# Norm statistics made where tiles are made, two norms in one pass, the residual stored and added by tile, input in four loads, latents stage written out

### What does this kernel compute?

```python
x = x + gat(layernorm(x), adj, ...)          # graph attention, 3327 x 3327
x = x + ffn0(layernorm(x)[None], ...)[0]     # below
x = x + gcn(layernorm(x), adj, W, b)         # dis * adj * dis @ x @ W.T + b
x = x + moe(layernorm(x)[None], ...)[0]      # 32 experts, top 2, capacity

def ffn0(h):                                 # latent attention, then 16 + 1 experts
    x = rmsnorm(h, w_in_norm)
    c_q, ckv_kr = x @ w_dq, x @ w_dkv        # latents of 128 each, and a rope part
    qcr = rmsnorm(c_q, w_qnorm) @ w_uq       # 8 heads x (64 + 32)
    kv = rmsnorm(c_kv, w_kvnorm) @ w_ukv     # 8 heads x (64 + 64)
    # rope on the 32-wide parts, softmax attention over all rows, 8 heads
    x = o @ w_o + h
    y = rmsnorm(x, w_post_norm)
    return shared_swiglu(y) + routed_top4_swiglu(y) + x
```

### What does the change do?

`load_inputs` loads X by four transfers and does not wait for them; the first norm waits for each part as it comes to it. `gat`, `attend`, `experts_dense` and `conv_aggregate` run `bn_stats` on each tile after they have added to it, into a kept `core.stats`, and `latent_down` does so for the latents; the norms behind them take those. `normalise_twice` does the layer norm and the RMS norm of the second layer in one pass: the second root comes from the first variance. `gat` stores each tile of X from GpSimd as it is done (`spill` is gone), and `experts_dense` loads and adds two tiles of it in each chunk (`add_back` is gone). `latent_up` is written out without loops, its rope tables are loaded before the norms, it has five accumulators in place of four, takes the low part one unit later, and does the value tiles among the units.

```diff
 def load_inputs(core, A):
-            sp.dma_start(core.X[:, :, :], A["x"].rearrange("(t p) c -> p t c", p=P)).then_inc(x_loaded, 16)
-            sp.wait_ge(x_loaded, 16)
+            for n, (a, b) in enumerate(X_PARTS):      # (0, 7), (7, 14), (14, 20), (20, 26)
+                sp.dma_start(core.X[:, a:b, :], ...[:, a:b, :]).then_inc(core.x_loaded[n], 16)
 def normalise(...):
-                        dve.bn_stats(stats[:, at, g * 6:g * 6 + 6], src[:, at, g * W:(g + 1) * W]).then_inc(stats_done, 1)
-            dve.wait_ge(stats_done, T * groups)
+            if not ready:
+                for (a, b), loaded in parts:
+                    dve.wait_ge(loaded, 16)
+                    for t in range(a, b):
+                        dve.bn_stats(stats[:, t, :], src[:, t, :]).then_inc(stats_done, 1)
+                dve.wait_ge(stats_done, T)
+def normalise_twice(core, tag, X, T_out, eps, rms_eps, weight):
+            for n in range(PAIRS):                                        # VectorE
+                for q in range(2):
+                    t = n * 2 + q
+                    dve.tensor_scalar(X[:, t, :], X[:, t, :], mv[:, t, 0:1], rstd[:, t:t + 1], ALU.subtract, ALU.mult).then_inc(centred, 1)
+                if n > 1:
+                    store(n - 2)                                          # half of T_out
...
+            for n in range(PAIRS):                                        # ScalarE
...
+                    act.activation(slot[n % 2][:, q, :], X[:, t, :], ACT.Copy, scale=rrms[:, t:t + 1]).then_inc(staged, 1)
+                if n > 0:
+                    store(n - 1)                                          # the other half
 def gat(...):
+        @block.gpsimd
+        def _(pool):
+            with pool.Fori(0, T) as t:
+                pool.wait_ge(added, t + 3)
+                pool.dma_start(x_dram[:, bass.ds(t, 1), :], core.X[:, bass.ds(t, 1), :]).then_inc(spilled, 16)
+            pool.wait_ge(spilled, 16 * T)
+                    if g == 2 and not (isinstance(t, int) and t == 0):
+                        count(t - 1)                                      # bn_stats of tile t - 1
 def latent_down(...):
+        @block.vector
+            for t in range(T):
+                dve.wait_ge(kept, t + 3)
+                for g in range(2):
+                    dve.bn_stats(stats[:, t, g * 6:g * 6 + 6], C[:, t, g * LAT:(g + 1) * LAT]).then_inc(counted, 1)
 def latent_up(...):
-            load(cs[:, 0, :], A["rope"][0])
-            load(cs[:, 1, :], A["rope"][1])
-            with pe.Fori(0, NCH) as c:
-                    pe.wait_ge(lo_done, c * NU + (u + 1))
...
-            for t in range(T):
-                pe.wait_ge(v_kept, t + 1)
-                pe.matmul(pv[t % 2][:, :], CT[:, 1, t * P:(t + 1) * P], wv[:, :, :], start=True, stop=True).then_inc(v_prod, 1)
+            for k in range(NK):                                           # 88 units
+                if k >= PAS:
+                    pe.wait_ge(lo_done, k - PAS + 1)
+                if kind[1] == "r" and ropes(k):
+                    pe.wait_ge(roped, 3 * ropes(k))
...
+                if k in V_AT:
+                    t = V_AT[k]
+                    if t >= 2:
+                        pe.wait_ge(v_kept, t - 1)
+                    pe.matmul(pv[t % 2][:, :], CT[:, 1, t * P:(t + 1) * P], wv[:, :, :], start=True, stop=True).then_inc(v_prod, 1)
 def attend(...):
+            def count(c, q):
+                at = bass.ds(tiles(0, c, q), 1)
+                dve.wait_ge(o_added, (HEADS - 1) * T + tiles(0, c, q) + 2)
+                dve.bn_stats(core.stats[:, at, :], H[:, at, :]).then_inc(counted, 1)
 def experts_dense(...):
+                    if e == 8:
+                        both = bass.ds(c * 2, 2)
+                        dve.wait_ge(back_loaded, c * 16 + 16)
+                        dve.tensor_tensor(H[:, both, :], H[:, both, :], back[:, :, :], ALU.add).then_inc(back_added, 1)
                 dve.wait_ge(y_done, c * ALL + (ALL + 2))
+                dve.wait_ge(back_added, c + 2)
                 for q in range(2):
                     at = bass.ds(c * 2 + q, 1)
                     done = dve.tensor_tensor(H[:, at, :], H[:, at, :], y[q], ALU.add)
                 done.then_inc(added, 1)
+                dve.wait_ge(added, c + 2)
+                for q in range(2):
+                    at = bass.ds(c * 2 + q, 1)
+                    dve.bn_stats(core.stats[:, at, :], H[:, at, :]).then_inc(counted, 1)
 def conv_aggregate(...):
                     add(i * 2 + s, s)
+                    count(i * 2 + s)
```

More of the change, by code:

```diff
@@ L83, in load_inputs @@
     core.ident = core.keep("ident", [P, P])
-    x_loaded, ident_zero, ident_set = core.sem("x_loaded"), core.sem("ident_zero"), core.sem("ident_set")
+    core.stats = core.keep("stats", [P, T, 6])
+    core.x_loaded = [core.sem(f"x_loaded{n}") for n in range(len(X_PARTS))]
+    ident_zero, ident_set = core.sem("ident_zero"), core.sem("ident_set")
     with Stage(core) as st:
@@ L212, in _, with store @@
             act.wait_ge(stored, PAIRS + 2)
+def normalise_twice(core, tag, X, T_out, eps, rms_eps, weight):
+    PAIRS = T // 2
+    mv_done = core.sem(tag + "_mv_done")
+    step = core.sem(tag + "_step")
+    root_done = core.sem(tag + "_root_done")
+    centred = core.sem(tag + "_centred")
+    staged = core.sem(tag + "_staged")
+    turned = core.sem(tag + "_turned")
+    stored = [core.sem(f"{tag}_stored{k}") for k in range(KD)]
+    with Stage(core) as st:
+        mv = st.sb(tag + "_mv", [P, T, 2])
+        var = st.sb(tag + "_var", [P, T])
+        square = st.sb(tag + "_square", [P, T])
+        root = st.sb(tag + "_root", [P, T])
+        rstd = st.sb(tag + "_rstd", [P, T])
+        var2 = st.sb(tag + "_var2", [P, T])
+        root2 = st.sb(tag + "_root2", [P, T])
+        rrms = st.sb(tag + "_rrms", [P, T])
+        slot = [st.sb(f"{tag}_slot{s}", [P, 2, D]) for s in range(2)]
+        turn = [[st.ps(f"{tag}_turn{s}_{k}", [P, 4, P]) for k in range(KD)] for s in range(2)]
+        block = st.block()
+        @block.vector
+        def _(dve):
+            for t in range(T):
+                done = dve.bn_aggr(mv[:, t, :], core.stats[:, t, :])
+            done.then_inc(mv_done, 1)
+            dve.wait_ge(mv_done, 1)
+            dve.tensor_scalar(var[:, :], mv[:, :, 1], eps, None, ALU.add).then_inc(step, 1)
+            dve.wait_ge(root_done, 1)
+            dve.reciprocal(rstd[:, :], root[:, :]).then_inc(step, 1)
+            dve.wait_ge(step, 2)
+            dve.tensor_tensor(square[:, :], rstd[:, :], rstd[:, :], ALU.mult).then_inc(step, 1)
+            dve.wait_ge(step, 3)
+            dve.tensor_tensor(var2[:, :], mv[:, :, 1], square[:, :], ALU.mult).then_inc(step, 1)
+            dve.wait_ge(step, 4)
+            dve.tensor_scalar(var2[:, :], var2[:, :], rms_eps, None, ALU.add).then_inc(step, 1)
+            dve.wait_ge(root_done, 2)
+            dve.reciprocal(rrms[:, :], root2[:, :]).then_inc(step, 1)
+            dve.wait_ge(step, 6)
+            def store(n):
+                dve.wait_ge(turned, n + 1)
+                dve.tensor_scalar(T_out[:, 1, n * 2 * P:(n + 1) * 2 * P], turn[n % 2][1][:, 0:2, :].rearrange("p q c -> p (q c)"),
+                                  weight[:, 1:2], None, ALU.mult).then_inc(stored[1], 1)
+            for n in range(PAIRS):
[4 more added lines that the diff above has]
+                    store(n - 2)
+            store(PAIRS - 2)
+            store(PAIRS - 1)
+            dve.wait_ge(stored[1], PAIRS)
+        @block.tensor
+        def _(pe):
+            for n in range(PAIRS):
+                pe.wait_ge(staged, 2 * n + 2)
+                if n > 1:
+                    pe.wait_ge(stored[0], n - 1)
+                    pe.wait_ge(stored[1], n - 1)
+                for q in range(2):
+                    for k in range(KD):
+                        done = pe.transpose(turn[n % 2][k][:, q, :], slot[n % 2][:, q, k * P:(k + 1) * P], core.ident[:, :])
+                done.then_inc(turned, 1)
+        @block.scalar
+        def _(act):
+            act.wait_ge(step, 1)
+            act.activation(root[:, :], var[:, :], ACT.Sqrt).then_inc(root_done, 1)
+            act.wait_ge(step, 5)
+            act.activation(root2[:, :], var2[:, :], ACT.Sqrt).then_inc(root_done, 1)
+            act.wait_ge(step, 6)
+            def store(n):
+                act.wait_ge(turned, n + 1)
+                act.activation(T_out[:, 0, n * 2 * P:(n + 1) * 2 * P], turn[n % 2][0][:, 0:2, :].rearrange("p q c -> p (q c)"),
+                               ACT.Copy, scale=weight[:, 0:1]).then_inc(stored[0], 1)
+            for n in range(PAIRS):
+                if n > 1:
+                    act.wait_ge(turned, n - 1)
+                for q in range(2):
+                    t = n * 2 + q
+                    act.wait_ge(centred, t + 1)
+                    act.activation(slot[n % 2][:, q, :], X[:, t, :], ACT.Copy, scale=rrms[:, t:t + 1]).then_inc(staged, 1)
+                if n > 0:
```

(152 more changed lines are left out.)

90 lines of the change are left out of this document (52 added, 38 removed).

### Where does the old version spend its time?

How to read it: one execution, slowest core, us unless ns; L and a number is a source line. 1 busy time by engine, 2 the same in 40 slices (tenths; PEclk the granted TensorE clock), 3 DMA queues, 4 the chain that set the end, 5 groups by cost and what they waited for, 6 DMA issues and landing times. The chain is left out here.

```text
span 4397.1 us, 68659 instructions
## 1 busy us (share of the span) xinstructions
PE 3738.3 (85%) x20052; PEld 2778.3 (63%) x20052; DVE 2588.3 (59%) x4544; ACT 1672.8 (38%) x2699; POOL 1124.5 (26%) x1018
## 2 busy tenths in 40 slices
PE   4999657689999999999999999995699985993381
PEld 3888532256666666666666666663699984992371
DVE  4787536477767676776767677434433345444264
ACT  2777333114343434343434443442433332320250
POOL 0000000013343333343434333440233321002315
PEclk8999879669999999999999999996899997995695
DMA  2323027610010101001010100000311122533474
GB/s 103 109 109 123 33 84 258 156 37 6 6 41 5 41 6 41 6 4 42 4 43 4 40 6 6 3 0 2 105 52 57 52 72 84 182 144 100 138 216 115
DMA packets 166159, 289.43 MB, mean 66 GB/s; under 512 B 47155, under 2 KB 143781, under 8 KB 156914
## 3 DMA queue, kind: packets, MB, share of 16 engines
q1 hardware_dynamic: 155148, 256.98, 18.7%
q0 software_dynamic: 10864, 30.67, 2.2%
HBM read 214.88 MB, written 72.97 MB: 65 GB/s over the span
## 5 line engine op out<-in xcount | busy, mean ns | idle before, releaser
L1152 ACT ACTIVATE at_P<-at_S 128x512 f32<-128x512 f32 x1352 | 808.7, 598 | 922.4 <-PE at_S L1199 792.9
L1039 DVE TENSOR_REDUCE at_part<-at_T 128x512 f32 (+1 forms) x1092 | 745.6, 690 | 407.3 <-PE at_T L1176 405.4
L1024 POOL TENSOR_TENSOR at_even<-at_even,at_P 128x512 f32<-128x512 f32 x568 | 732.3, 1289 | 810.8 <-ACT at_P L1152 804.7
L1214 PE MATMUL at_UR<-at_P,at_V 128*64 128x512 f32 x2496 | 598.9, 596 | 0.0
L1199 PE MATMUL at_S<-at_Qhi,at_Khi 98*128 (+1 forms) x1248 | 523.8, 420 | 1.5 <-ACT at_P L1152 1.4
L1199 PE MATMUL at_S<-at_Qlo,at_Khi 98*128 (+1 forms) x1248 | 488.8, 392 | 0.0
L1199 PE MATMUL at_S<-at_Qhi,at_Klo 98*128 (+1 forms) x1248 | 488.0, 391 | 0.0
L1176 PE MATMUL at_T<-at_Khi,at_Qhi 98*128 (+1 forms) x1092 | 425.3, 400 | 0.0
L1052 DVE TENSOR_TENSOR at_odd<-at_odd,at_P 128x512 f32<-128x512 f32 x560 | 404.7, 723 | 27.6 <-ACT at_P L1152 7.4
L1021 POOL TENSOR_TENSOR at_even<-at_P 128x512 f32<-128x512 f32 x56 | 72.1, 1287 | 1363.1 <-ACT at_P L1152 994.9
L1214 PEld LDWEIGHTS at_UR<-at_P,at_V 128*64 128x64 f32 x2496 | 182.6, 137 | 357.4 <-issue 331.8
(11 more groups left out here) (311 smaller groups left out, 6902.3 us busy)
## 6 DMA issues: line engine op xcount, KB each, us to landing
ga_adj<-in_adj_dram SPq DMA_DIRECT2D x26, 1664.0 KB, 6.8
ca_adj<-in_adjT_dram SPq DMA_DIRECT2D x26, 1664.0 KB
ed_rows<-combine SPq DMA_DIRECT2D x52, 512.0 KB, 3.7
es_w<-in_L_ffn_W_dram SPq DMA_DIRECT2D x64, 256.0 KB
qc<-lu_hilo SPq DMA_DIRECT2D x32, 416.0 KB, 3.1
kc<-lu_hilo SPq DMA_DIRECT2D x32, 416.0 KB, 3.2
slots_in<-rt_zero POOLq DMA_DIRECT2D x11, 768.0 KB, 14.0
es_x<-slots_in SPq DMA_DIRECT2D x32, 264.0 KB
```

The source lines that it names most:

```text
L1024: pool.tensor_tensor(even[:, :], even[:, :], Pr[slot_p(kind, j)][:, :], ALU.add).then_inc(even_sum, 1)
L1039: dve.tensor_reduce(part[:, at, n:n + 1].rearrange("p a t -> p (a t)"), Tp[slot][:, :], AX.X, ALU.max).then_inc(top_part, 1)
L1152: act.activation(Pr[slot_p(kind, j)][:, :], Sp[slot_s(kind, j)][:, :], ACT.Exp, scale=SCALE).then_inc(expd, 1)
L1214: done = pe.matmul(Up[half * UP:(half + 1) * UP, :], V[b][:, j, :], Pr[slot_p(kind, j)][:, :], start=(j < 2), stop=(j >= T - 2))
```

### What were the times without the change?

| what | value |
|---|---|
| the profiled execution's own time | 4398.72 us |
| its span | 4397.1 us |
| TensorE busy | 3738.3 us (85%) |
| VectorE busy | 2588.3 us (59%) |
| ScalarE busy | 1672.8 us (38%) |
| GpSimd busy | 1124.5 us (26%) |
| load of X issued, first statistics | 0.95 us, 15.91 us |
| first statistics, last `ga_XT` store of the first norm | 15.91 us, 41.8 us |
| second norm pair (`ln_la`, `rms_la`): first statistics, last slot | 507.08 us, 555.9 us |
| statistics of `rms_latent` | 587.31 us to 597.84 us |
| `latent_up`: first load issued, first matmul, last unit split, last value tile | 618.89, 637.63, 775.6, 805.45 us |
| matmul busy in it: units, values | 106.5 us, 27.1 us |
| dense experts: 13 chunks | about 3150 us to 3618.1 us |

### What happened to the run time?

New time over old: 0.9776, so faster.

The changed kernel takes 4305.62 us (median of 4 runs, 4303.68 to 4306.48) against 4404.21 us before (also the median of 4): ratio 0.9776, 95% interval 0.9761 to 0.9792, which is 98.6 us less. Its profiled execution took 4305.97 us (span 4304.3 us).

The account below looks back on a forecast made before the run. Stages were taken as a chain, gaining where VectorE or a transfer holds it, losing where VectorE work precedes a waiting TensorE. Terms 15 + 15 + 10 + 8 + 23 + 7 + 8 + 2 + 20 - 11 = 97 us: 4403.65 to 4307, range 4285 to 4333.

Parts of the forecast that it names:

- Spill and first statistics: Between graph attention and the second layer's norms: the store of X and the first statistics go, saving about 15 us.
- Two norms in one pass: Second layer's norms: second statistics, a barrier and a separate scaling pass go, against about 1.6 us a pair, saving 15 us.
- Latents' statistics: Down projection: the latents' statistics, 10.5 us, hide under TensorE; counted as 10 us saved.
- tables: Wait before the up projection: rope tables loaded early leave only the small weights, 8 us less.
- experts' norm: The norm of the experts: saves 7 us.
- last norm: The last norm of the kernel: saves 8 us.
- add-back: From the last dense add to the end of the following statistics: 23 us shrink to some 3, saving 20 us.
- Up projection: Units and values, 168 us in a row, take 145 us interleaved, bounded by TensorE and bytes stored: 23 us less.
- Dense experts: At 12 chunk ends where TensorE already waits 1.5 us, two 0.41 us statistics and a wait cost 11 us.
- Back-add in idle time: Dense experts: the back-add in mid-chunk fits in idle time, with no cost counted.
- Strongest way to the other side: Attention stage, 2000 us: denser work lowers TensorE's granted clock, 6% eats the sum, giving 4425 us; slower overall had chance 0.02.

### Why was the prediction right, and where it was not?

The kernel before took 4404.21 us and the kernel after 4305.62 us; 4307 us had been forecast. The main cause of the gain is the stage that projects the latents up to queries, keys and values. Put alone into the kernel before, with its tables loaded early, it took 4349.53 us against 4404.55, so it gave about half of the whole (55 of 98.6 us as timed, 44 of 92.9 us between the profiled executions). The rest is VectorE work and transfers that stood alone between two stages: the statistics of whole norms, the store of the residual and its add. Part of that was lost again in the dense experts, which with the statistics out of the chunk's end would have let the kernel take 4273.54 us. That the total came out closely was luck, as errors cancelled: by the trace the up projection gave 17 us and the norm pass 6 us more than forecast, the dense stage took back 15 us more, the graph attention 2.5 us and the last stretch 8 us that were not forecast.

- **Spill and first statistics, 15 us.** Held: 12.9 us from the last matmul of the graph attention to the first scaling of the norm. Some 6 us remain there between the last statistic and the first aggregation, with the last tile's store and the barrier between. A cost not forecast stood in front of it: the main loop of the graph attention took 386.5 to 386.6 us in place of 383.0 in every kernel with the statistic and the store of each tile in it. The statistic, 0.42 us a tile, runs there right before VectorE's copy of the attention weights (`ga_W`), and TensorE's weight loads waited 10.1 us for that copy in place of 5.4; the two additions were not taken apart by a run.
- **Two norms in one pass, 15 us.** Too small: 21.2 us by the trace. I had taken 1.6 us a pair of tiles; the pass ran at about 1.2 us a pair, as VectorE, ScalarE and TensorE overlapped. With two passes put back the stretch from the last matmul of the graph attention had 20.5 us more by the trace (52.5 against 32.0), and the kernel took 4317.03 us, 11.4 us more; the last stretch of that trace was 7.6 us shorter, for no reason found.
- **Latents' statistics 10, tables 8, experts' norm 7, last norm 8, add-back 20.** Held, at 10.4, 9.0, 6.5, 8.4 and 21.3 us (the 6.5 us include the attention; from its last add to the first scaling it is 13.8 us before and 6.6 after, 7.2 us). These are the terms read straight from one engine's rows between two stages, where nothing else ran.
- **Up projection, 23 us (168 us to 145, bounded by TensorE at 134 us and by the stores).** The term that was mis-sized: by the trace 39.6 us, from 176.0 to 136.4, with the stores at the end. To the last value tile or unit the 168 us became 119, and what is left behind them, the last stores and a barrier, grew from 8 to 18 us. The 134 us were a sum of busy times by line, 106.5 for the units and 27.1 for the values, in which matmuls that overlap count twice; the windows, which count each moment once, have 125 us before and 117 us after. Nor had I asked what held the units back. It was TensorE's distance: it started unit k when VectorE had done with unit k - 3. With the values moved back behind the units the stage took 145.9 us; with the low part made at once and the distance of three put back 148.5 us; with all of these 174.9 us, where before had 176.0. With the low part made at once and the distance of five kept it took 136.2 us, so the distance alone is 12 us. The kernel without the later low part took 4305.48 us, the time of the kernel after, and the written-out code is worth 1 us of the stage.
- **Dense experts, 11 us back.** The mechanism was right and the size was not: 26.4 us. The chain at the chunk's end (last down projection, adds, statistics, next `ed_a`, next gate product) was read rightly, and TensorE's waits in it grew from 17.6 to 27.8 us. What was missed is that the longer wait also costs the clock: in 11 of 12 chunks the clock's mean fell to 0.96, in the one looked at closely TensorE ran 3.4 us at 1.2 GHz behind the wait, and its busy time in the stage grew by 16.2 us. With the statistics moved behind experts 3 and 5 of the next chunk, the stage took 457.8 us (459.4 before), the clock was 1.00 and the kernel took 4273.54 us.
- **Back-add in idle time.** Held: it is 1.26 us long in a gap of 0.83 us, yet the stage with it and without the statistics at the end took 457.8 us, no longer than the 459.4 of before. What takes up the rest was not looked at.
- **Strongest way to the other side (a lower clock in the attention stage, 4425 us).** It did not come: the attention took 2162 us after and before, at a mean clock of 0.97 in both. Its time was also a little off by its own terms: 6% of 2000 us is 120 us, which less the 97 us saved makes 4427 us. The clock did fall, but in the dense experts, and behind a longer wait.

### What carries over to other kernels?

Work moved "into" a producer stage is best put at a point where the next engine in line is not waiting: the same two statistics cost 28 us of the dense stage at the chunk's end and nothing that can be seen behind experts 3 and 5 of the next chunk. When a pipelined stage has no full engine, look at how far ahead the first engine may run before counting work, and take the bound of the stage from a view that counts each moment once. A wait of TensorE that grows may have to be priced twice, once for its length (10.2 us here) and once for what its clock does behind it (16.2 us here).

### What did the runs show that was not expected?

- In the dense experts TensorE's granted clock stayed at 1.00 after chunk-end waits of 1.3 to 1.5 us, fell in 8 of 12 chunks with waits of about 2.05 us, and in 11 of 12 with 2.3 to 2.4 us. At one of the latter TensorE had restarted at 2.4 GHz 1.5 us before the clock fell, so the matmuls that pay are not the first behind the wait.
- The attention stage took from 2160.6 to 2173.4 us in kernels that share its code. In the longest of these its clock showed 0.96 to 0.98 in three of twelve parts where the kernel before had 0.99 to 1.00 in all but the first part.
- The stores of the units went from 247 to 317 GB/s once TensorE ran five units ahead, with the values still behind them; with the values among them all stores together ran at 313 GB/s. In the kernel after, SyncE's issue of one of them grew from a median of 0.37 us to 1.0 to 1.2 us; a full queue would explain it, but no run tests that.
